# Mixer output product: its bank among the rotating PSUM buffers, the residual added by the vector engine, its matmuls regrouped

## The chip, the cores and the metric

One Trainium2 chip, one of its cores. The metric is the device time of one execution of the whole program in microseconds (us). Engines: PE is TensorE, DVE is VectorE, ACT is ScalarE, POOL is GpSimd, SP is the engine whose queue issues all DMAs of this kernel.

## The reference

An input of 4 sequences x 2048 tokens x 512 channels (f32) goes through three blocks, each added to the residual stream: a feed-forward block, a selective-scan mixer, and the feed-forward block again. The change lies in the mixer alone:

```python
xz = x_in @ W_in                       # 512 -> 2 x 1024, x_in is the centred input
x, z = jnp.split(xz, 2, axis=-1)
x = silu(depthwise_conv4(x) + conv_b)
Bm, Cm = jnp.split(x @ W_x, 2, axis=-1)          # 16 + 16 columns
delta = jax.nn.softplus(x @ W_dt + b_dt)
# per token: h = exp(delta * A) * h + delta * B * x ;  y = sum over 16 states of h * C
y = (y + x * D) * silu(z)
out = y @ W_out + residual             # 1024 -> 512
```

## The kernel before

The mixer works through 32 chunks of 256 tokens, eight for each of the four sequences. Channels lie on partitions in 8 blocks b of 128, and the 16 states in 4 groups g of 4, so a chunk has 32 units n = 4b + g. Every engine runs a loop body for chunk i over n = 0 to 31. What belongs to a unit is done in an order written out by hand: lists such as `OUT_AT` give, for each piece of work, the unit of which body it stands in. A value of 32 or more is a unit of the next chunk's body, and a negative one is a unit of the body before. Engines meet only at semaphores, so an engine may run ahead of another as far as the buffers let it.

In each unit POOL forms delta*B*x for four states (`mx_dbu`, L961), and multiplies half of the states by C (`mx_hp`, L942). ACT forms exp(delta*A) into one of three PSUM banks (`mx_ps_da`, L1120). DVE runs four scans (L1209) and multiplies the other half of the states by C (`mx_hc`, L1221). PE adds the states up with an identity (`mx_ps_y`, L1365 and L1375).

Beside this run the projections. The names that matter here, with the units of a body in which they stand:

- the input product of the chunk after next or the next one (PE, L1303) in n = 3, 7, 11, ... 31. ACT's first tap of the convolution (`first_tap`, L983) reads it one unit later, and DVE's three further taps (`conv`, L1175) follow in n = 0, 4, 8, ... 28.
- the gate product (PE, L1314) in n = 1, 5, 9, ... 29. It writes the PSUM bank that the taps of the unit before have just read, and waits for `s_cq`, which DVE's last tap raises.
- the product for delta (PE, L1332) in n = 0, 4, ... 28, read by ACT's `relu` two units later. Its result goes through exp and log (L1044) to POOL's `add_log` (L931).
- the product for B and C (`bc_product`, PE, L1323) in n = 22, copied out by ACT in n = 24, stored to DRAM, and spread over all partitions by SP in eight DMAs.
- the output product (`out_product`, PE, L1342). For each half j of the tokens it has four parts of two channel blocks; a part is four matmul instructions of 512 columns.

The B/C product and the output product share one PSUM bank, `ps_c`, that the PE never clears: all its matmuls have `start=False`. ACT writes zeros into it ahead of the B/C product (`clear_bc`, L1021), and the residual ahead of the output product (`residual`, L1010). After the output product ACT copies the bank into the tile `xo` (`copy_out`, L1015), from where SP stores it. In the last chunk alone DVE adds the residual while it evacuates (`last_residual`, L1200).

Of the kernel before, what the change touches and what calls it, by code (L numbers as in the profile page):

```python
# [14 lines left out]
F32 = mybir.dt.float32  # L15
F32R = mybir.dt.float32r
ALU = mybir.AluOpType
# [25 lines left out]
NM = 4  # L43
NL = 4
NA = 3
NP = 2
ROW = SEQ + PAD_L + PAD_R


# [634 lines left out]
def mixer_phase(nc, hT_pad, xs_in, ahead, w_dt, w_out, w_k, mu_r, mu_k, bc_dram, out):  # L684
# [8 lines left out]
    with ExitStack() as ctx:  # L693
# [3 lines left out]
        def sem(n):  # L697
            return ctx.enter_context(nc.semaphore(f"mx_{n}"))
# [20 lines left out]
        xo = sb("xo", [P, TJ, DM])  # L719

        ps_y = [ctx.enter_context(nc.psum_tensor(f"mx_ps_y{n}", [P, 512], F32)) for n in range(2)]
        ps_c = ctx.enter_context(nc.psum_tensor("mx_ps_c", [P, 512], F32))
        ps_da = [ctx.enter_context(nc.psum_tensor(f"mx_ps_da{n}", [P, SD, T], F32)) for n in range(NA)]
        ps_m = [ctx.enter_context(nc.psum_tensor(f"mx_ps_m{n}", [P, 512], F32)) for n in range(NP)]

# [36 lines left out]
        s_ya = sem("last_state_added")  # L762
        s_g = sem("gated")
        s_x = sem("xs_loaded")
        s_bz = sem("bc_cleared")
        s_ri = sem("residual_in_psum")
        s_o = sem("out_ready")
        s_out = ahead.s_x2
        s_rst = sem("state_zeroed")
# [3 lines left out]

        IN_AT = [NG * b - NU - 9 for b in range(ND)]
        GATE_AT = [NG * b - 11 for b in range(ND)]
        BC_AT, CLEAR = [-10], -1
        DT_AT = [NG * b - 8 for b in range(ND)]
        U_SILU_AT = [2 * NG * k - NU - 3 for k in range(ND // 2)]
        Z_SILU_AT = [2 * NG * k - 3 for k in range(ND // 2)]
        YG_AT = [NG * b + NG + 5 for b in range(ND)]  # L780
        OUT_AT = [NU - 6, NU - 2, NU + 2, NU + 7, NU + 11, NU + 14, NU + 15, NU + 18]
        OUT_PARTS = len(OUT_AT) // TJ
        LAST_OUT_AT = [24, 26]
        RES_AT = [NU - 7, NU + 9]
        EVAC_AT = [NU + 9, NU + 20]
        TAPS, ZCOPY, COPY = 1, 1, 2
        RELU, EXP, LOG, ADD = 2, 2, 3, 4
# [7 lines left out]
        def is0(i):  # L795
            return isinstance(i, int) and i == 0
# [16 lines left out]

        def in_bank(b):
            return ps_m[(b + 1) % 2]

        def over_chunks(eng, prologue, body, sequence=None, epilogue=None):

# [19 lines left out]
        def _(sp):  # L838
# [14 lines left out]
            def store_out(i):  # L853

                sp.wait_ge(s_o, TJ * (i + 1))
                sp.dma_start(out_v[i], xo[:, :, :]).then_inc(s_out, 16)

            def chunk(i, par, b_next, c_next):

                sp.wait_ge(s_pz, ND * (i + 1))  # L860
                if not (isinstance(i, int) and i + 2 > LAST):
                    load_hT(b_next, c_next, par)
                if not is0(i):
                    store_out(i - 1)
                    sp.wait_ge(s_out, 16 * i)
                    sp.dma_start(xo[:, :, :], xs_v[i]).then_inc(s_x, 16)
                store_bc(i + 1)
                sp.wait_ge(s_bcd, 16 * (i + 2))
                for g in range(NG):

                    sp.wait_ge(s_m1, NU * i + NU - NG + g + 1)
                    spread(g, bs, s_bl, 0)
                for g in range(NG):
                    sp.wait_ge(s_m2, NU * i + NU - NG + g + 1)
                    sp.wait_ge(s_pr, NU * i + NU - NG + g + 1)
                    spread(g, cs, s_cl, DS)

            load_hT(0, 1, 1)
            sp.dma_start(w_dt_sb[:, :, :], w_dt.rearrange("(f p) n -> p f n", p=P)).then_inc(s_wdt, 16)
# [95 lines left out]
        def _(act):  # L975
# [24 lines left out]
                act.wait_ge(s_zc, ND * c + (2 * k + 2))  # L1000
                A.activation(q, q, ACT.Silu).then_inc(s_zs, 2)

            def residual(c, j):

                act.wait_ge(s_x, 16 * (c + 1))
                if j == 0:
                    act.wait_ge(s_bc, 16 * (c + 2))
                else:
                    act.wait_ge(s_o, TJ * c + j)
                A.activation(ps_c[:, :], xo[:, j, :], ACT.Copy).then_inc(s_ri, 1)  # L1010

            def copy_out(c, j):

                act.wait_ge(s_po, TJ * c + (j + 1))
                A.activation(xo[:, j, :], ps_c[:, :], ACT.Copy).then_inc(s_o, 1)  # L1015

            def clear_bc(c):

                if not (isinstance(c, int) and c < 2):
                    act.wait_ge(s_o, TJ * (c - 1))  # L1020
                A.activation(ps_c[0:2 * DS, 0:T], w_x_sb[0:2 * DS, :, :].rearrange("p k n -> p (k n)"), ACT.Copy,  # L1021
                             scale=0.0).then_inc(s_bz, 1)

            def copy_bc(c):
                act.wait_ge(s_pb, c + 1)
                if not is0(c):
# [49 lines left out]
            def prologue():  # L1076
                act.wait_ge(s_wv, 16 * 6)
                A.preload_act_table_set("silu_and_others")
                for n in range(EARLIEST, 0):
                    for b, c in due_before(IN_AT, n, TAPS):  # L1080
                        first_tap(c, c, b)
                    if n == DT_AT[0] + RELU:
                        A.preload_act_table_set("natural_log_exp_and_others")
                    for b, c in due_before(DT_AT, n, RELU):
                        relu(c, b)
                    for b, c in due_before(GATE_AT, n, ZCOPY):
                        copy_z(c, c, b)
                    for b, c in due_before(BC_AT, n, CLEAR):
                        clear_bc(c)
                    for b, c in due_before(BC_AT, n, COPY):  # L1090
                        copy_bc(c)
                    for b, c in due_before(DT_AT, n, EXP):
                        exp_neg(c, b)
                    for b, c in due_before(DT_AT, n, LOG):
                        log(c, b)
                    if due_before(Z_SILU_AT, n):
                        A.preload_act_table_set("silu_and_others")
                    for k, c in due_before(U_SILU_AT, n):
                        silu_u(c, c, k)
                    for k, c in due_before(Z_SILU_AT, n):  # L1100
                        silu_z(c, c, k)
                    if due_before(Z_SILU_AT, n):
                        A.preload_act_table_set("natural_log_exp_and_others")

            def body(i, par):
                for n in range(NU):
# [23 lines left out]
                        keep(i - 1, NU + n - KEEP_LAG)  # L1130
                    for bb, s in due(GATE_AT, n, i, ZCOPY):
                        copy_z(i + s, (par + s) % 2, bb)
                    for bb, s in due(BC_AT, n, i, CLEAR):
                        clear_bc(i + s)
                    for bb, s in due(BC_AT, n, i, COPY):
                        copy_bc(i + s)
                    for j, s in due(EVAC_AT, n, i):
                        copy_out(i + s, j)
                    for j, s in due(RES_AT, n, i):
                        if not (isinstance(i, int) and i + s == LAST):  # L1140
                            residual(i + s, j)
                    for bb, s in due(DT_AT, n, i, EXP):
                        exp_neg(i + s, bb)
                    for bb, s in due(DT_AT, n, i, LOG):
# [17 lines left out]
        def _(dve):  # L1162
# [31 lines left out]
                dve.wait_ge(s_ya, ND * c + (b + 1))  # L1194
                V.tensor_tensor(q, ps_y[b % 2][:, 0:T], q, ALU.mult).then_inc(s_g, 1)

            def last_residual(j):
                dve.wait_ge(s_po, TJ * LAST + (j + 1))
                dve.wait_ge(s_x, 16 * (LAST + 1))
                V.tensor_tensor(xo[:, j, :], ps_m[j][:, :], xo[:, j, :], ALU.add).then_inc(s_o, 1)  # L1200

            def scan(i, n, half, k):
                b, g = divmod(n, NG)
# [36 lines left out]
            def finish(i, par, n):  # L1240

                for b, s in due(YG_AT, n, i):
                    add_last_state(i + s, b)
                for b, s in due(YG_AT, n, i):
                    gated(i + s, (par + s) % 2, b)

# [30 lines left out]
            def epilogue():  # L1277
                for n in range(NU):
                    for b in due_after(YG_AT, n):
                        with_skip(LAST, LAST % 2, b)  # L1280
                        add_last_state(LAST, b)
                        gated(LAST, LAST % 2, b)
                for j in range(TJ):
                    last_residual(j)

            over_chunks(dve, prologue, body, sequence, epilogue)

# [1 line left out]
        def _(pe):  # L1289
# [27 lines left out]

            def bc_product(c, cp):

                pe.wait_ge(s_bz, c + 1)  # L1320
                pe.wait_ge(s_u, ND * (c + 1))
                for k in range(ND):
                    ins = M.matmul(ps_c[0:2 * DS, 0:T], w_x_sb[:, k, :], u[:, cp, k, :],  # L1323
                                   start=False, stop=(k == ND - 1), skip_group_check=True)
                ins.then_inc(s_pb, 1)

            def dt_product(c, cp, b):
# [7 lines left out]

            def out_product(c, cp, j, bs):

                if bs[0] == 0:
                    pe.wait_ge(s_ri, TJ * c + (j + 1))
                pe.wait_ge(s_g, ND * c + (bs[-1] + 1))  # L1340
                for b in bs:
                    ins = M.matmul(ps_c[:, :], gy[:, cp, b, j * P:(j + 1) * P], w_out_sb[:, b, :],  # L1342
                                   start=False, stop=(b == ND - 1), skip_group_check=True)
                if bs[-1] == ND - 1:
                    ins.then_inc(s_po, 1)

# [47 lines left out]
            def body(i, par):  # L1394
                for n in range(NU):
# [2 lines left out]
                        for j in range(TJ):  # L1398
                            last_out_product(j, range(2 * k, 2 * k + 2))
                    for part, s in due(OUT_AT, n, i):  # L1400
                        if isinstance(i, int) and i + s == LAST:
                            continue
                        j, k = divmod(part, OUT_PARTS)
                        out_product(i + s, (par + s) % 2, j, range(ND // OUT_PARTS * k, ND // OUT_PARTS * (k + 1)))
                    for b, s in due(BC_AT, n, i):
# [109 lines left out]
```

## Time and profile before

| | |
|---|---|
| median of 3 runs | 5339.5 us (5339.06 to 5340.39) |
| profiled execution, its own time | 5339.06 us |
| its span in the trace | 5336.3 us |
| busy, share of the span | PE 98%, weight loads 79%, DVE 90%, POOL 77%, ACT 70% |

In the 40 slices of the span DVE, ACT and POOL step up in slice 6 or 7 and down again in slice 36 or 37: that stretch is the mixer, and outside of it the feed-forward blocks keep PE alone near 90% or above. Times in rows are microseconds from the start of the span; PE's matmuls are pipelined, so a long row of them is best measured from its start to the start of the row behind it.

### The profile page before, as it was taken

How to read it: one execution, taken by the hardware profiler on the slowest of the kernel's cores; microseconds unless marked ns; L12 is line 12 of the kernel's file. 1: busy time of each engine (PE TensorE's matmuls, PEld its weight loads, DVE VectorE, ACT ScalarE, POOL GpSimd, SP SyncE). 2: the span in 40 equal slices, each digit the busy share in tenths (PEclk: the TensorE clock that was granted, in tenths of full speed). 3: DMA queues.
4: the chain of work that ended last, by engine and by line, in shares of the span. 5: the costliest groups of instructions: out<-in, count | busy, mean ns of one | idle time of the engine just before them, and what ended most of it. 6: DMA issues, size and time to landing. Idle time of an engine off the chain costs nothing. (4 is left out here: it accounts for less than half of the span.)

```text
span 5336.3 us, 78977 instructions
## 1 busy us (share of the span) xinstructions
PE 5230.7 (98%) x22912; PEld 4235.9 (79%) x22912; DVE 4793.8 (90%) x8052; ACT 3733.2 (70%) x9340; POOL 4104.4 (77%) x2212
## 2 busy tenths in 40 slices
PE   8999989999999999999999999999999999979999
PEld 6777768888888888888878888888888888758887
DVE  6777679999999999999999999999999999976775
ACT  4656567777777777777777777777777777744443
POOL 1111069999999999999999999999999999941110
PEclk9999999999999999999999999999999999989999
DMA  2222221111111111111111111111111111111111
GB/s 81 91 75 87 91 107 44 45 51 55 54 49 44 45 45 45 45 45 45 49 50 48 45 49 52 56 53 45 44 44 45 44 45 45 60 53 58 63 48 47
DMA packets 137341, 291.35 MB, mean 55 GB/s; under 512 B 23280, under 2 KB 40688, under 8 KB 136944
## 3 DMA queue, kind: packets, MB, share of 16 engines
q1 hardware_dynamic: 136944, 286.75, 15.8%
q8 instruction: 165, 2.70, 0.2%
q14 instruction: 232, 1.90, 0.1%
HBM read 218.53 MB, written 68.18 MB: 54 GB/s over the span
## 5 line engine op out<-in xcount | busy, mean ns | idle before, releaser
L961 POOL TENSOR_TENSOR mx_dbu<-mx_bs,mx_du 128x1024 f32<-128x1024 f32 x1024 | 2408.5, 2362 | 32.9 <-POOL mx_du L954 21.9
L1120 ACT ACTIVATE mx_ps_da<-mx_dl,mx_a 128x256 f32<-128x256 f32 x4096 | 1776.4, 465 | 67.9 <-DVE mx_hp L1209 33.4
L1209 DVE TENSOR_TENSOR_SCAN mx_hp<-mx_ps_da,mx_hst,mx_dbu 128x256 f32<-128x256 f32 x2048 | 1504.4, 735 | 27.9 <-ACT mx_ps_da L1120 25.1
L1209 DVE TENSOR_TENSOR_SCAN mx_ps_da<-mx_ps_da,mx_hst,mx_dbu 128x256 f32<-128x256 f32 x2048 | 1416.8, 737 | 18.1 <-ACT mx_hst L1050 8.2
L942 POOL TENSOR_TENSOR mx_hp<-mx_hp,mx_cs 128x1024 f32<-128x1024 f32 (+1 forms) x576 | 1221.6, 2121 | 1.1 <-ACT mx_hst L1050 1.1
L1365 PE MATMUL mx_ps_y<-mx_hc,mx_ident 128*128 128x256 f32 x4096 | 1053.5, 380 | 0.0
L1375 PE MATMUL mx_ps_y<-mx_hp,mx_ident 128*128 128x256 f32 x3584 | 946.6, 381 | 14.6 <-POOL mx_hp L942 14.5
L1332 PE MATMUL mx_ps_m<-mx_u,mx_w_dt 128*128 128x256 f32 x4096 | 925.9, 379 | 0.2 <-issue 0.2
L1365 PEld LDWEIGHTS mx_ps_y<-mx_hc,mx_ident 128*128 128x128 f32 x4096 | 779.7, 190 | 106.9
L1332 PEld LDWEIGHTS mx_ps_m<-mx_u,mx_w_dt 128*128 128x128 f32 x4096 | 778.1, 190 | 106.4 <-issue 0.6
L1375 PEld LDWEIGHTS mx_ps_y<-mx_hp,mx_ident 128*128 128x128 f32 x3584 | 677.3, 190 | 194.2 <-issue 89.3
L1221 DVE TENSOR_TENSOR mx_hc<-mx_ps_da,mx_cs 128x512 f32<-128x512 f32 x1024 | 682.7, 667 | 15.2 <-PE mx_ps_y L1365 15.2
L1068 ACT ACTIVATE mx_hst<-mx_ps_da 128x2 f32<-128x2 f32 x1022 | 172.3, 169 | 659.3 <-DVE mx_hc L1221 658.1
L246 POOL TENSOR_TENSOR f_rstd<-f_ve,f_half 128x4 f32<-128x4 f32 x48 | 48.4, 1009 | 705.4 <-DVE f_ve L414 705.3
L1314 PE MATMUL mx_ps_m<-mx_hT,mx_w_in 128*128 128x256 f32 x2048 | 489.8, 381 | 17.5 <-DVE mx_u L1175 17.4
L1303 PE MATMUL mx_ps_m<-mx_hT,mx_w_in 128*128 128x259 f32 x2048 | 492.3, 383 | 7.3 <-PEq L59 5.2
L1303 PEld LDWEIGHTS mx_ps_m<-mx_hT,mx_w_in 128*128 128x128 f32 x2048 | 389.5, 190 | 107.0 <-issue 48.8
L1342 PE MATMUL mx_ps_c<-mx_w_out,mx_gy 128*128 128x512 f32 x992 | 466.1, 592 | 0.0
L1314 PEld LDWEIGHTS mx_ps_m<-mx_hT,mx_w_in 128*128 128x128 f32 x2048 | 384.8, 190 | 84.7 <-DVE mx_u L1175 31.5
L1175 DVE SCALAR_TENSOR_TENSOR mx_u<-mx_ps_m,mx_cw,mx_u 128x256 f32<-128x256 f32 x768 | 365.6, 476 | 45.9 <-ACT mx_u L983 27.2
L252 POOL TENSOR_TENSOR mx_w_in<-f_xhT 128x2048 f32<-128x2048 f32 x30 | 109.0, 3634 | 317.3 <-ACT f_xhT L302 317.3
L1342 PEld LDWEIGHTS mx_ps_c<-mx_w_out,mx_gy 128*128 128x128 f32 x992 | 188.5, 190 | 131.4 <-issue 118.6
(120 smaller groups left out, 6907.5 us busy)
## 6 DMA issues: line engine op xcount, KB each, us to landing
mx_bs<-bc_scratch SPq DMA_DIRECT2D x128, 512.0 KB, 3.6
mx_cs<-bc_scratch SPq DMA_DIRECT2D x128, 512.0 KB, 3.7
mx_hT<-hT_scratch SPq DMA_DIRECT2D x32, 518.0 KB, 4.1
hT_scratch<-f_h2T SPq DMA_DIRECT2D x16, 1024.0 KB, 8.3
mx_xo<-xs_scratch SPq DMA_DIRECT2D x32, 512.0 KB, 3.6
x_scratch<-mx_xo SPq DMA_DIRECT2D x32, 512.0 KB, 2.9
f_x<-in_L_attn_inp SPq DMA_DIRECT2D x12, 1024.0 KB, 6.2
xs_scratch<-f_x SPq DMA_DIRECT2D x12, 1024.0 KB, 4.3
```

The costliest lines, as they stand in the source:

```text
L942: G.tensor_tensor(h, h, cs[:, g:g + k, SD:SG, :], ALU.mult).then_inc(s_pr, k)
L961: G.tensor_tensor(dbu[:, n % NM], bs[:, g], bcast(du[:, b % 2, :], SG), ALU.mult).then_inc(s_m1, 1)
L1120: ins = A.activation(ps_da[DA_BANK[p]][:, k, :], dl[:, b % NL, :], ACT.Exp, scale=a_sb[:, b, s:s + 1])
L1175: V.scalar_tensor_tensor(out=q, in0=in_bank(b)[:, step:step + T], scalar=cw[:, step, b:b + 1], in1=q, op0=ALU.mult, op1=ALU.add).then_inc( ...
L1209: ins = V.tensor_tensor_scan(da if half == 0 else hp[:, n % NH, k, :], da, dbu[:, n % NM, s, :], hst[:, b, SG * g + s:SG * g + s + 1], ALU ...
L1221: V.tensor_tensor(hc[:, n % NC, :, :], ps_da[DA_BANK[2 * n]][:, :, :], cs[:, g, 0:SD, :], ALU.mult).then_inc(s_m2, 1)
L1303: ins = M.matmul(in_bank(b)[:, 0:TH], w_in_sb[:, f, b * P:(b + 1) * P], hT[cp][:, f, :], start=(f == 0), stop=(f == NB - 1))
L1314: ins = M.matmul(m_bank(b)[:, 0:T], w_in_sb[:, f, DI + b * P:DI + (b + 1) * P], hT[cp][:, f, PAD_L:PAD_L + T], start=(f == 0), stop=(f == ...
L1332: ins = M.matmul(m_bank(b)[:, 0:T], w_dt_sb[:, k, b * P:(b + 1) * P], u[:, cp, k, :], start=(k == 0), stop=(k == ND - 1))
L1342: ins = M.matmul(ps_c[:, :], gy[:, cp, b, j * P:(j + 1) * P], w_out_sb[:, b, :], start=False, stop=(b == ND - 1), skip_group_check=True)
L1365: ins = M.matmul(ps_y[b % 2][:, 0:T], ident[:, :], hc[:, n % NC, k, :], start=(g == 0 and k == 0), stop=False, skip_group_check=True)
L1375: ins = M.matmul(ps_y[b % 2][:, 0:T], ident[:, :], hp[:, n % NH, k, :], start=False, stop=(g == NG - 1), skip_group_check=True)
```

## The change

The bank `ps_c` becomes the third of the `ps_m` buffers (the number of banks stays 8). The B/C product and the output product begin with `start=True`, so ACT's clearing, its residual copy and its copy-out go. DVE adds the residual from `xo` to the bank in n = 9 and n = 20, between `add_last_state` and `gated` (in n = 20 between the second and third tap). The first two parts of the output product move from n = 26 and 30 of the same body to n = 2 and 3 of the next one; the third from n = 2 to n = 6, and the fourth stays in 7. In the DMA queue the store of `xo` moves behind the four spreads of B, and the load of the next residual behind the second spread of C, with its wait for the store ahead of that spread.

```diff
-NP = 2
+NP = 3
-        ps_c = ctx.enter_context(nc.psum_tensor("mx_ps_c", [P, 512], F32))
-        BC_AT, CLEAR = [-10], -1
+        BC_AT = [-10]
-        OUT_AT = [NU - 6, NU - 2, NU + 2, NU + 7, NU + 11, NU + 14, NU + 15, NU + 18]
+        OUT_AT = [NU + 2, NU + 3, NU + 6, NU + 7, NU + 11, NU + 14, NU + 15, NU + 18]
-        RES_AT = [NU - 7, NU + 9]
         EVAC_AT = [NU + 9, NU + 20]
+        ps_c = ps_m[2]
 # SP, chunk():
-                if not is0(i):
-                    store_out(i - 1)
-                    sp.wait_ge(s_out, 16 * i)
-                    sp.dma_start(xo[:, :, :], xs_v[i]).then_inc(s_x, 16)
                 store_bc(i + 1)
...
+                if not is0(i):
+                    store_out(i - 1)
                 for g in range(NG):
+                    if g == 1 and not is0(i):
+                        sp.wait_ge(s_out, 16 * i)
                     sp.wait_ge(s_m2, NU * i + NU - NG + g + 1)
                     sp.wait_ge(s_pr, NU * i + NU - NG + g + 1)
                     spread(g, cs, s_cl, DS)
+                    if g == 1 and not is0(i):
+                        sp.dma_start(xo[:, :, :], xs_v[i]).then_inc(s_x, 16)
 # ACT: residual, copy_out and clear_bc are gone, with their places in the body
 # DVE:
-            def last_residual(j):
-                dve.wait_ge(s_po, TJ * LAST + (j + 1))
-                dve.wait_ge(s_x, 16 * (LAST + 1))
-                V.tensor_tensor(xo[:, j, :], ps_m[j][:, :], xo[:, j, :], ALU.add).then_inc(s_o, 1)
+            def residual(c, j):
+                dve.wait_ge(s_po, TJ * c + (j + 1))
+                dve.wait_ge(s_x, 16 * (c + 1))
+                ps = ps_m[j] if isinstance(c, int) and c == LAST else ps_c
+                V.tensor_tensor(xo[:, j, :], ps[:, :], xo[:, j, :], ALU.add).then_inc(s_o, 1)
 # finish():
                 for b, s in due(YG_AT, n, i):
                     add_last_state(i + s, b)
+                for j, s in due(EVAC_AT, n, i):
+                    residual(i + s, j)
 # PE:
             def bc_product(c, cp):
-                pe.wait_ge(s_bz, c + 1)
+                if not (isinstance(c, int) and c < 2):
+                    pe.wait_ge(s_o, TJ * (c - 1))
...
-                                   start=False, stop=(k == ND - 1), skip_group_check=True)
+                                   start=(k == 0), stop=(k == ND - 1))
             def out_product(c, cp, j, bs):
-                if bs[0] == 0:
-                    pe.wait_ge(s_ri, TJ * c + (j + 1))
+                if bs[0] == 0 and j == 0:
+                    pe.wait_ge(s_bc, 16 * (c + 2))
+                elif bs[0] == 0:
+                    pe.wait_ge(s_o, TJ * c + j)
...
-                                   start=False, stop=(b == ND - 1), skip_group_check=True)
+                                   start=(b == 0), stop=(b == ND - 1), skip_group_check=True)
```

## Rows read from the trace of the kernel before

**Rows 1.** Busy time by engine, seven stretches of 500 us in the mixer, summed

```profile
sum 3500.00, PE 3495.29 PEld 2842.99 DVE 3411.02 ACT 2701.93 POOL 3437.29; mean PE 499.33 PEld 406.14 DVE 487.29 ACT 385.99 POOL 491.04
```

**Rows 2.** Waits, 2000 to 3000 us (eight chunks): us in total, times, longest

```profile
DVE mx_hp L1209 <- ACT mx_ps_da L1120: 6.5, 15, 0.6
DVE mx_hc L1221 <- PE mx_ps_y L1365: 3.9, 8, 0.5
ACT mx_u L983 <- PE mx_ps_m L1303: 47.3, 38, 2.5
POOL mx_dl L931 <- ACT mx_en L1044: 7.7, 10, 2.3
```

**Rows 3.** PE in order of time, units 25 to 29: start, length, instructions

```profile
2064.27 1.89 PE L1314 MATMUL mx_ps_m<-mx_hT,mx_w_in 128*128 128x256 f32 x8
...
2071.17 1.92 PE L1303 MATMUL mx_ps_m<-mx_hT,mx_w_in 128*128 128x259 f32 x8
...
2079.40 1.89 PE L1314 MATMUL mx_ps_m<-mx_hT,mx_w_in 128*128 128x256 f32 x8
```

**Rows 4.** PE in order of time, units 13 to 17 of the next body

```profile
2140.18 2.00 PE L1314 MATMUL mx_ps_m<-mx_hT,mx_w_in 128*128 128x256 f32 x8
...
2147.18 1.88 PE L1342 MATMUL mx_ps_c<-mx_w_out,mx_gy 128*128 128x512 f32 x4
2148.90 1.92 PE L1303 MATMUL mx_ps_m<-mx_hT,mx_w_in 128*128 128x259 f32 x8
...
2157.12 1.89 PE L1314 MATMUL mx_ps_m<-mx_hT,mx_w_in 128*128 128x256 f32 x8
```

**Rows 5.** PE in order of time, units 21 to 25 of that body

```profile
2172.25 1.89 PE L1314 MATMUL mx_ps_m<-mx_hT,mx_w_in 128*128 128x256 f32 x8
...
2175.80 3.64 PE L1323 MATMUL mx_ps_c<-mx_u,mx_w_x 128*32 128x256 f32 x16
...
2181.20 1.92 PE L1303 MATMUL mx_ps_m<-mx_hT,mx_w_in 128*128 128x259 f32 x8
...
2189.43 1.89 PE L1314 MATMUL mx_ps_m<-mx_hT,mx_w_in 128*128 128x256 f32 x8
```

**Rows 6.** DVE's taps in order of time, six of nine: units 24, 28, 12, 16, 20, 24

```profile
2061.47 1.50 DVE L1175 SCALAR_TENSOR_TENSOR mx_u<-mx_ps_m,mx_cw,mx_u 128x256 f32<-128x256 f32 x3
...
2076.82 1.50 DVE L1175 SCALAR_TENSOR_TENSOR mx_u<-mx_ps_m,mx_cw,mx_u 128x256 f32<-128x256 f32 x3
...
2138.62 1.50 DVE L1175 SCALAR_TENSOR_TENSOR mx_u<-mx_ps_m,mx_cw,mx_u 128x256 f32<-128x256 f32 x3
...
2154.32 1.50 DVE L1175 SCALAR_TENSOR_TENSOR mx_u<-mx_ps_m,mx_cw,mx_u 128x256 f32<-128x256 f32 x3
...
2169.70 1.50 DVE L1175 SCALAR_TENSOR_TENSOR mx_u<-mx_ps_m,mx_cw,mx_u 128x256 f32<-128x256 f32 x3
...
2186.63 1.50 DVE L1175 SCALAR_TENSOR_TENSOR mx_u<-mx_ps_m,mx_cw,mx_u 128x256 f32<-128x256 f32 x3
```

**Rows 7.** Groups of instructions by line: busy us, mean ns | idle before, releaser

```profile
L1221 DVE TENSOR_TENSOR mx_hc<-mx_ps_da,mx_cs 128x512 f32<-128x512 f32 x1024 | 682.7, 667 | 15.2 <-PE mx_ps_y L1365 15.2
...
L1015 ACT ACTIVATE mx_xo<-mx_ps_c 128x512 f32<-128x512 f32 x62 | 35.6, 575 | 0.0
...
L1200 DVE TENSOR_TENSOR mx_xo<-mx_ps_m,mx_xo 128x512 f32<-128x512 f32 x2 | 1.4, 691 | 1.4 <-PE mx_ps_m L1353 1.4
```

**Rows 8.** SP's queue in order of time: the spreads of B, then of C

```profile
2068.72 13.17 SPq L845 DMA_DIRECT2D mx_bs<-bc_scratch  x4
2082.85 12.72 SPq L845 DMA_DIRECT2D mx_cs<-bc_scratch  x4
```

**Rows 9.** The page's DMA issues: KB each, us from issue to landing

```profile
x_scratch<-mx_xo SPq DMA_DIRECT2D x32, 512.0 KB, 2.9
```

**Rows 10.** PE after a long wait: in brackets the idle time before it

```profile
734.78 3.52 PE L1314 MATMUL mx_ps_m<-mx_hT,mx_w_in 128*128 128x256 f32 x8 [4.30 <-DVE mx_u L1175]
...
2722.19 1.99 PE L1314 MATMUL mx_ps_m<-mx_hT,mx_w_in 128*128 128x256 f32 x8 [2.07 <-DVE mx_u L1175]
```

More of the change, by code:

```diff
@@ L764, in mixer_phase @@
         s_x = sem("xs_loaded")
-        s_bz = sem("bc_cleared")
-        s_ri = sem("residual_in_psum")
         s_o = sem("out_ready")
@@ L1001, in silu_z @@
                 A.activation(q, q, ACT.Silu).then_inc(s_zs, 2)
[L1003 to L1022, printed above, removed]
             def copy_bc(c):
@@ L1087, in prologue @@
                         copy_z(c, c, b)
-                    for b, c in due_before(BC_AT, n, CLEAR):
-                        clear_bc(c)
                     for b, c in due_before(BC_AT, n, COPY):
@@ L1132, in body @@
                         copy_z(i + s, (par + s) % 2, bb)
-                    for bb, s in due(BC_AT, n, i, CLEAR):
-                        clear_bc(i + s)
                     for bb, s in due(BC_AT, n, i, COPY):
                         copy_bc(i + s)
[L1137 to L1141, printed above, removed]
                     for bb, s in due(DT_AT, n, i, EXP):
@@ L1283, in epilogue @@
                 for j in range(TJ):
-                    last_residual(j)
+                    residual(LAST, j)
             over_chunks(dve, prologue, body, sequence, epilogue)
@@ L1400, in body @@
                     for part, s in due(OUT_AT, n, i):
-                        if isinstance(i, int) and i + s == LAST:
-                            continue
                         j, k = divmod(part, OUT_PARTS)
```

## The prediction, made before the changed kernel was run

> **What bounds the kernel now.** I read the busy table by stretches of the mixer first. The reader is to see that no engine has room to spare: of 500 us PE is busy 499.3, POOL 491.0 and DVE 487.3, and only ACT, with 386.0, has slack [rows 1]. So busy shares don't decide; who waits for whom does. In the table of waits, over eight chunks, ACT waits 47.3 us for PE's input product, DVE 6.5 us for ACT and 3.9 us for PE, POOL 7.7 us for ACT's log [rows 2]. ACT is the engine that waits most, so its own load sets nothing.
>
> Then I read the order of time on PE and DVE, because they hold each other. Gate product (PE, unit 4k+1) waits for DVE's taps of unit 4k; input product (PE, 4k+3) feeds ACT's first tap and so DVE's taps of unit 4k+4. I cut the chunk into eight steps, from one group of taps to the next, and take two numbers from each. *Late* is how long after the end of the taps the gate product starts. *Reach* is how long after it the input product ends.
>
> - Step 24: taps end at 2061.47 + 1.50 = 2062.97 [rows 6]; the gate starts at 2064.27, late 1.30; the input product ends at 2071.17 + 1.92 = 2073.09, reach 10.12 [rows 3]. DVE's step to the next taps is 2076.82 − 2061.47 = 15.35 [rows 6], PE's, gate to gate, 15.13 [rows 3]. It holds one part of the output product.
> - Step 12: late 2140.18 − 2140.12 = 0.06, reach 2150.82 − 2140.12 = 10.70, DVE's step 15.70, PE's 16.94 [rows 4, 6]. It holds two parts.
> - Step 20: late 2172.25 − 2171.20 = 1.05, reach 2183.12 − 2171.20 = 11.92, DVE's step 16.93, PE's 17.18 [rows 5, 6]. It holds the B/C product and no part.
>
> DVE's step is 15.35 as long as the reach stays small, and 15.35 + (reach − 10.35) beyond: 0.35 more at 10.70, 1.58 more at 11.92. That is the bound now: DVE's 15.35 in six of eight steps, PE's crowding in two. The sum is 6 x 15.35 + 15.70 + 16.93 = 124.73 us for a chunk.
>
> **The change part by part.**
>
> *ACT loses work.* Two copy-outs and two residual copies of about 0.58 us each [rows 7] and a smaller clearing go. What it hides behind: ACT arrives at the first tap and waits there for PE, 47.3 us in eight chunks [rows 2]. So this is worth 0. At most it gives back all that DVE waits for ACT and PE, (6.5 + 3.9) / 8 = 1.3 us a chunk.
>
> *DVE gains two adds a chunk.* The same instruction exists in the last chunk, 0.69 us long [rows 7]; the product of the same shape takes 0.67 [rows 7]. The end of a DVE instruction overlaps the start of the next, so I take 0.59 each, an estimate between 0 (if they fill gaps) and 0.69; it turns out below that the sum hardly depends on it. They fall in steps 8 and 16 (n = 9 and n = 20, ahead of the last tap), so those steps grow from 15.35 to 15.94.
>
> The Trainium skill (Perfetto Trace Analysis, Optimizing Scalar/DVE Operations) says that where DVE is saturated it may pay to move work to ScalarE; this change goes the other way, and DVE is at 97% here [rows 1]. By that rule alone the price would be the two adds, the second rival below.
>
> *PE's out parts are regrouped.* A part takes 2148.90 − 2147.18 = 1.72 us [rows 4]. Now steps 24, 28, 0, 4 and 8 hold one part each, 12 two and 16 one. Afterwards 24 and 28 hold none, 0 and 4 two each, 8 one, 12 two, 16 one. PE's step with none is 15.13 − 1.72 = 13.41, with two 16.85 (16.94 where the gate had to wait). The reach beyond the lateness is 10.12 − 1.30 = 8.82 with one part, 7.10 with none, 10.54 with two (10.64 in step 12, after a wait), 11.92 − 1.05 = 10.87 with the B/C product.
>
> PE can't use the freed time in steps 24 and 28: its gate product waits for DVE's taps, and late can't fall below 0.06. So I go through the chunk with: late of the next step = late + PE's step − DVE's step, not below 0.06.
>
> - 24: late 1.30, DVE 15.35, PE 13.41, so PE waits 0.70 us. 28: late 0.06, DVE 15.35, PE waits 1.94.
> - 0: late 0.06, reach 10.70, DVE 15.70, PE 16.94. 4: late 1.30, reach 11.84, DVE 16.84, PE 16.85.
> - 8: late 1.31, reach 10.13, DVE 15.94, PE 15.13. 12: late 0.50, reach 11.04, DVE 16.04, PE 16.85.
> - 16: late 1.31, DVE 15.94, PE 15.13. 20: late 0.50, reach 11.37, DVE 16.37, PE 17.18, which leads back to 1.31.
>
> The sum is 15.35 + 15.35 + 15.70 + 16.84 + 15.94 + 16.04 + 15.94 + 16.37 = 127.53, that is 2.80 us more than 124.73. The price of DVE's adds has no share in it: with 0 instead of 0.59 steps 8 and 16 are shorter, the lateness is carried on, and steps 12 and 20 grow by as much. From unit 1 to unit 25 PE is never idle and paces DVE; in steps 24 and 28 DVE paces PE.
>
> *Waits on PE.* The waits on ACT's clearing and residual go; PE shows no idle time there, so 0. In their place the second half's first part (n = 11) waits for DVE's add of n = 9. Taps end unit 8 on DVE, a unit takes 15.35 / 4 = 3.8 us, and the add closes the next one, so it ends some 4.5 us after the taps. PE gets there later: from gate to input product are 2071.17 − 2064.27 = 6.90 us with one part [rows 3], so 5.18 without it, and it starts 1.31 late, which makes 6.5. Hidden with 2 us to spare. Were it not, the B/C product, the input product and all of PE would stand behind it. The B/C product's wait for the add of n = 20 is behind the gate product, which waits for the same unit's third tap: 0. `start=True` in place of a cleared bank: 0, the instructions are the same.
>
> *SP.* The four spreads of B are issued until 2068.72 + 13.17 = 2081.89, those of C from 2082.85 on [rows 8]. The store fits into that gap (0.4 us to issue), and lands at about 2082.3 + 2.9 = 2085.2 [rows 9]. The second spread of C now waits for it, but goes out only about (12.72 − 0.4) / 3 = 4.1 us after the first, at 2086.9. So 0, with 1.7 us to spare. If it were late, the spread of C for group 1 and POOL's and DVE's products with it would be. Afterwards the residual's load has eight units of time until n = 9.
>
> *Where it counts.* Bodies 1 to 30 have the full pattern; body 0 has no output product of a chunk before, body 31 no next chunk, so I put both at 0. 30 x 2.80 = 84 us. The profiled execution took 5339.06 us, of which 5336.3 are its span; 5339.1 + 84 = 5423 us. Its time is the lowest of the three runs, and their median is 0.4 us above.
>
> **The rivals.**
>
> - *Only DVE's adds count.* If PE's crowding is soaked up somewhere (buffers that I don't see), DVE pays 2 x 0.59 a chunk: 31 x 1.18 = 37, 5376 us. For it: DVE is nearly full [rows 1]. Against: step 12 shows what two parts cost.
> - *Both add up.* 2.80 + 1.18 = 3.98 a chunk, 30 x 3.98 = 119, 5458 us. This needs DVE to start each step from its own late end with no slack left.
> - *Faster.* ACT's relief lets the exponentials arrive earlier, and DVE's waits of 1.3 us a chunk vanish [rows 2]: 31 x 1.3 = 40, 5299 us. It decides if ACT's wait at the first tap, and not PE's lateness, is a result of ACT's own load. Against it: PE's work alone, from gate 1 to gate 25, is 98.1 us for six steps of DVE that have 92.1.
> - *Nothing happens*, 5339 us: the gains on ACT and the crowding on PE cancel.
> - *PE's clock.* After 4.30 us of idle time eight matmuls took 3.52 us instead of 1.89, after 2.07 us they took 1.99 [rows 10]. The new waits (0.70 and 1.94) are on the safe side. If one of them still dropped the clock, each chunk would pay at least 1.6 us more (3.52 − 1.89): 30 x 4.4 = 132, 5471 us. The Trainium skill (TensorE: Matmul & The Clock Gate, Why this matters for your kernels) warns of idle gaps in the middle of a kernel in the same sense; the two rows agree.
>
> **How the numbers follow.** PE-paced crowding 0.62, adds alone 0.12, both 0.10, clock 0.03, nothing 0.06, faster 0.07. The likeliest has a range of its own. If ACT's relief moves the knee of the reach by up to 1 us, late at 24 is 2.3 and PE idles 1.0 less: 1.8 a chunk, 5393 us. If PE pays more for each wait, 3.6 a chunk, 5447 us. The range of 8 in 10 takes in the adds alone and most of both together: 5370 to 5455. A change within 0.2% (11 us) can't be told from none here; faster by more 0.07, within 0.07, slower 0.86.
>
> **What would show it.** In the profile after, PE's gate product should wait for DVE's tap (L1175) about 2.6 us a chunk, nearly all at units 29 and 1; now it hardly does. ACT's first tap should wait longer for PE at units 8 and 16, and DVE's wait for `mx_ps_da` should appear at unit 8, the largest, and at 16. The step of DVE at 4 should be near 16.8, those at 24 and 28 unchanged at 15.35. POOL should be idle 2 to 3 us a chunk more. The prediction is wrong if PE's gate products show no wait, if steps 0 and 4 stay near 15.4, or if a DMA or DVE's add shows up as what PE waits for.

## The result, and the profile after

| | before | after |
|---|---|---|
| median, us | 5339.94 (4 runs) | 5426.95 (5426.66 to 5429.24, 4 runs) |
| span of the profiled execution, us | 5336.3 | 5426.0 |
| ratio | 1 | 1.0164 (95% interval 1.0146 to 1.0181) |

The change makes the kernel slower by 87 us. First the busy time by stretches, the same seven as in [rows 1]:

```profile
sum 3500.00, PE 3430.59 PEld 2786.01 DVE 3363.38 ACT 2570.19 POOL 3360.03; mean PE 490.08 PEld 398.00 DVE 480.48 ACT 367.17 POOL 480.00
```

PE was busy 499.3 of 500 us, now it is 490.1. DVE was busy 480.5 where it was 487.3, although it got more work: a chunk takes longer now, so fewer of them fit into the stretch. Per chunk DVE's busy time rose, from about 121.6 to 122.5 us (the shares times 124.8 and 127.52 us). So all engines wait more. The waits of the stretch 2000 to 3000 us, to be held against [rows 2] (us in total, times, longest):

```profile
DVE mx_hp L1181 <- ACT mx_ps_da L1098: 24.5, 32, 2.0
ACT mx_u L984 <- PE mx_ps_m L1277: 77.3, 48, 3.2
POOL mx_dl L932 <- ACT mx_en L1024: 27.8, 34, 2.3
PE mx_ps_m L1288 <- DVE mx_u L1146: 17.8, 14, 3.3
```

The first three grew: DVE's from 6.5 to 24.5, ACT's from 47.3 to 77.3, POOL's from 7.7 to 27.8. The fourth is PE's gate product waiting for DVE's taps, and it tells where the time went. PE's gate products (L1288) of one chunk in order of time, from unit 25 to unit 25 of the next body, with the idle time before them in brackets:

```profile
2095.36 1.89 PE L1288 MATMUL mx_ps_m<-mx_hT,mx_w_in 128*128 128x256 f32 x8
...
2109.45 2.00 PE L1288 MATMUL mx_ps_m<-mx_hT,mx_w_in 128*128 128x256 f32 x8 [0.52 <-DVE mx_u L1146]
...
2124.82 2.00 PE L1288 MATMUL mx_ps_m<-mx_hT,mx_w_in 128*128 128x256 f32 x8 [1.69 <-DVE mx_u L1146]
...
2141.76 1.89 PE L1288 MATMUL mx_ps_m<-mx_hT,mx_w_in 128*128 128x256 f32 x8
...
2158.61 1.89 PE L1288 MATMUL mx_ps_m<-mx_hT,mx_w_in 128*128 128x256 f32 x8
...
2173.73 1.89 PE L1288 MATMUL mx_ps_m<-mx_hT,mx_w_in 128*128 128x256 f32 x8
...
2190.57 1.89 PE L1288 MATMUL mx_ps_m<-mx_hT,mx_w_in 128*128 128x256 f32 x8
...
2205.70 1.89 PE L1288 MATMUL mx_ps_m<-mx_hT,mx_w_in 128*128 128x256 f32 x8
...
2222.88 1.89 PE L1288 MATMUL mx_ps_m<-mx_hT,mx_w_in 128*128 128x256 f32 x8
```

The brackets stand at units 29 and 1 and nowhere else. Behind the second one no wait is marked to the end: gate to gate 16.94, 16.85, 15.12, 16.84, 15.13 and 17.18 us. The other side of it, DVE's taps in the same time (six of nine: units 24, 28, 0, 4, 8, 24; compare [rows 6]) and DVE's wait for ACT in steps 4 and 12:

```profile
2092.55 1.50 DVE L1146 SCALAR_TENSOR_TENSOR mx_u<-mx_ps_m,mx_cw,mx_u 128x256 f32<-128x256 f32 x3
...
2107.90 1.50 DVE L1146 SCALAR_TENSOR_TENSOR mx_u<-mx_ps_m,mx_cw,mx_u 128x256 f32<-128x256 f32 x3
...
2123.26 1.50 DVE L1146 SCALAR_TENSOR_TENSOR mx_u<-mx_ps_m,mx_cw,mx_u 128x256 f32<-128x256 f32 x3
...
2138.96 1.50 DVE L1146 SCALAR_TENSOR_TENSOR mx_u<-mx_ps_m,mx_cw,mx_u 128x256 f32<-128x256 f32 x3
...
2153.90 0.75 DVE L1181 TENSOR_TENSOR_SCAN mx_hp<-mx_ps_da,mx_hst,mx_dbu 128x256 f32<-128x256 f32 x1 [1.36 <-ACT mx_ps_da L1098]
...
2155.80 1.50 DVE L1146 SCALAR_TENSOR_TENSOR mx_u<-mx_ps_m,mx_cw,mx_u 128x256 f32<-128x256 f32 x3
...
2185.86 0.75 DVE L1181 TENSOR_TENSOR_SCAN mx_hp<-mx_ps_da,mx_hst,mx_dbu 128x256 f32<-128x256 f32 x1 [0.73 <-ACT mx_ps_da L1098]
...
2220.07 1.50 DVE L1146 SCALAR_TENSOR_TENSOR mx_u<-mx_ps_m,mx_cw,mx_u 128x256 f32<-128x256 f32 x3
```

From 2092.55 to 2220.07 are 127.52 us. Most chunks of this trace have that length; of before, most have 124.78 to 124.87. The wait of 1.36 us is named after ACT, but ACT itself had just waited 2.60 us at its first tap for PE's input product:

```profile
2152.33 0.56 ACT L984 ACTIVATE mx_u<-mx_ps_m,mx_cb,mx_cw 128x256 f32<-128x256 f32 x1 [2.60 <-PE mx_ps_m L1277]
```

A reader who stops at the first name would relieve ACT, which is what this change did.

The residual's add on DVE, at unit 20, stands between the taps:

```profile
2203.14 0.98 DVE L1146 SCALAR_TENSOR_TENSOR mx_u<-mx_ps_m,mx_cw,mx_u 128x256 f32<-128x256 f32 x2
2204.04 0.68 DVE L1172 TENSOR_TENSOR mx_xo<-mx_ps_m,mx_xo 128x512 f32<-128x512 f32 x1
2204.64 0.47 DVE L1146 SCALAR_TENSOR_TENSOR mx_u<-mx_ps_m,mx_cw,mx_u 128x256 f32<-128x256 f32 x1
```

With it the taps take 2204.64 + 0.47 − 2203.14 = 1.97 us, 0.47 more than elsewhere. With all ends of taps read so, the steps from the trace stand beside the forecast:

| step | 24 | 28 | 0 | 4 | 8 | 12 | 16 | 20 | sum |
|---|---|---|---|---|---|---|---|---|---|
| forecast, us | 15.35 | 15.35 | 15.70 | 16.84 | 15.94 | 16.04 | 15.94 | 16.37 | 127.53 |
| measured, us | 15.35 | 15.36 | 15.70 | 16.84 | 15.75 | 16.22 | 15.84 | 16.46 | 127.52 |
| late at its start, measured | 1.31 | 0.05 | 0.06 | 1.30 | 1.31 | 0.68 | 1.30 | 0.59 | |

### The profile page after: what moved, and what is told of

The parts are those of the page before. It is cut to its first block and busy times, and to the rows that moved or that the text cites. A ratio compares the mean times of both kernels' runs of the same rounds, so it can differ in the third digit from the quotient of the medians.

```text
span 5426.0 us, 78894 instructions
## 1 busy us (share of the span) xinstructions
PE 5245.9 (97%) x22912; PEld 4241.1 (78%) x22912; DVE 4827.3 (89%) x8114; ACT 3653.4 (67%) x9184; POOL 4105.3 (76%) x2212
## 5 line engine op out<-in xcount | busy, mean ns | idle before, releaser
L1288 PE MATMUL mx_ps_m<-mx_hT,mx_w_in 128*128 128x256 f32 x2048 | 497.8, 386 | 86.8 <-DVE mx_u L1146 86.8
L1288 PEld LDWEIGHTS mx_ps_m<-mx_hT,mx_w_in 128*128 128x128 f32 x2048 | 386.8, 191 | 165.7 <-DVE mx_u L1146 113.7
L1319 PE MATMUL mx_ps_m<-mx_w_out,mx_gy 128*128 128x512 f32 x992 | 466.2, 592 | 0.0
L984 ACT ACTIVATE mx_u<-mx_ps_m,mx_cb,mx_cw 128x256 f32<-128x256 f32 x256 | 143.1, 559 | 306.8 <-PE mx_ps_m L1277 306.8
```

What stands on the lines that cost most here:

```text
L1288: ins = M.matmul(m_bank(b)[:, 0:T], w_in_sb[:, f, DI + b * P:DI + (b + 1) * P], hT[cp][:, f, PAD_L:PAD_L + T], start=(f == 0), stop=(f == ...
```

## The experiments

Each was timed in rounds with the kernel before on the same chip. The ratios are to it, with 95% intervals; such an interval is 10 to 18 us wide, so differences of a few us between two runs are read from the traces and not from the medians. Steps and lengths of chunks are read from each run's trace, as above.

**1. The regrouping alone.** The kernel before, with nothing changed but the list of places:

```diff
-        OUT_AT = [NU - 6, NU - 2, NU + 2, NU + 7, NU + 11, NU + 14, NU + 15, NU + 18]
+        OUT_AT = [NU + 2, NU + 3, NU + 6, NU + 7, NU + 11, NU + 14, NU + 15, NU + 18]
```

> The kernel before with only the eight places of the output parts changed; ACT still clears, copies the residual and copies out, the DMA queue is as it was. Theory (PE's crowding): the whole loss is here, a chunk of 127.5 us where it was 124.8, so 5339 + 30 x 2.8 = 5423 us, PE's gate products wait for DVE's taps about 2.6 us a chunk. Rival (DVE's adds): nothing is added to DVE, so 5339 us. Rival (both add up): between the two.

Measured 5421.7 us (before 5340.0), ratio 1.0153 (1.0139 to 1.0167). Most chunks last 127.5 us, and PE waits for the taps as in the changed kernel (waits of the stretch 2000 to 3000 us):

```profile
PE mx_ps_m L1314 <- DVE mx_u L1175: 15.0, 14, 1.7
ACT mx_u L983 <- PE mx_ps_m L1303: 83.5, 48, 2.6
```

82 of the 87 us are the order of PE's work and nothing else. DVE has no add here outside of the last chunk.

**2. All but the regrouping.** The changed kernel with the old list (and with the skip of the last chunk that it needs). It shares its runs of before with 1, 3 and 4.

```diff
-        OUT_AT = [NU + 2, NU + 3, NU + 6, NU + 7, NU + 11, NU + 14, NU + 15, NU + 18]
+        OUT_AT = [NU - 6, NU - 2, NU + 2, NU + 7, NU + 11, NU + 14, NU + 15, NU + 18]
```

> The changed kernel with the output parts back in their old places; DVE adds the residual, ACT is relieved, the DMA queue is the new one. Theory: almost all of the loss is gone. By the steps of the changed kernel's trace the add costs 0.40 us in step 8 and nothing in step 16, which makes 125.15 us for a chunk, 30 x 0.4 = 12 us over before: 5352 us, 5358 at most. Rival (DVE's adds at full price, 1.18 us a chunk): 5376 us. Rival (ACT's relief is worth something): at or below 5339 us.

Measured 5349.0 us, ratio 1.0017 (1.0008 to 1.0026), and 125.1 to 125.2 us for most chunks. Nine us are left: PE is not late enough to hide the add in step 8, where late is 0.43 at its start and 0.06, the floor, at its end (read in a chunk of 125.12 us). (The expectation took the add of unit 20 for free, since it went by starts of taps. By ends it costs 0.47 us in step 16, which step 20 gives back. The sum is the same.) ACT's relief brings nothing that shows.

**3. One part back.** The changed kernel with `NU - 6` in place of the first `NU + 2`.

> The changed kernel with one of the two early parts back in n = 26; the parts of the first half stand in n = 26, 3 (next body), 6, 7. Theory: the steps are 15.35 x 3, 15.70 (step 4), 15.75, 16.22, 15.35, 16.96, in sum 126.0 us, half of the loss: 5378 us; PE waits at units 29 and 1 for about 1 us in sum. A rival in which each moved part costs its own 1.72 us would give 5427 - 30 x 1.72 = 5375 us for this one, and with both back 5324 us, which the run with all parts in their old places tells apart.

Measured 5376.8 us, ratio 1.0069 (1.0055 to 1.0083), 126.00 us for a chunk. The steps are as expected but for steps 16 and 20, where the add falls as in run 2. PE waits at unit 1 alone, 0.73 us by the brackets; at unit 29 it is still 1.1 us late and doesn't wait. The rival of 1.72 us for each moved part would give 5375 us here, which this run can't tell apart; it fails on run 2, where it wants 5324 us and 5349 were measured. The loss follows the number of parts taken from steps 24 and 28: 9 us with none, 37 with one, 87 with two.

**4. The parts spread.** The changed kernel with both parts of the first half back, and the second half moved from 11, 14, 15, 18 to 11, 12, 14, 18:

```diff
+        OUT_AT = [NU - 6, NU - 2, NU + 2, NU + 7, NU + 11, NU + 12, NU + 14, NU + 18]
```

> The changed kernel with the output parts at n = 26, 30, 2, 7 for the first half and at 11, 12, 14, 18 for the second: no step but 8 and 20 has more than one part's work, and step 8 is the one in which DVE has its add. Theory: late never falls to the floor, PE is never idle, and the chunk is the sum of PE's work, 124.8 us: 5341 us, no difference to before. Rival (DVE's adds cost 0.4 to 1.2 us a chunk wherever PE stands): 5352 to 5376 us. Rival (ACT's relief can still be cashed in once PE is smooth): below 5330 us.

Measured 5335.9 us, ratio 0.9993 (0.9984 to 1.0002): no difference to before that the interval lets one claim. Most chunks last 124.78 us, and PE's late stays above the floor in every step of them. The busy table of the seven stretches:

```profile
sum 3500.00, PE 3495.76 PEld 2849.62 DVE 3434.61 ACT 2637.62 POOL 3438.62; mean PE 499.39 PEld 407.09 DVE 490.66 ACT 376.80 POOL 491.23
```

DVE is busier than before by 3.4 of 500 us [rows 1], and it costs nothing, because the time is PE's: 124.8 us of matmuls without a marked wait. While PE's work takes what it takes here, no order of the parts should get below that; none was tried that did. It beats the change by 91 us and only ties with before.

**5. DVE's adds doubled.** A second add of the same size behind each, into the bank that is free by then, with a weight tile as its input:

```diff
-                V.tensor_tensor(xo[:, j, :], ps[:, :], xo[:, j, :], ALU.add).then_inc(s_o, 1)
+                V.tensor_tensor(xo[:, j, :], ps[:, :], xo[:, j, :], ALU.add)
+                V.tensor_tensor(ps[:, :], ps[:, :], w_out_sb[:, 0, :], ALU.add).then_inc(s_o, 1)
```

> The changed kernel with a second add of the same size behind each residual add on DVE (it reads the bank and a weight tile and writes the bank, which is free by then; the output stays as it is). Theory: from gate 1 to gate 25 PE paces DVE, so DVE's added 2 x 0.59 us are taken from its waits: 5427 us, unchanged. Rival (the adds have a price of their own): 31 x 1.18 = 37 us more, 5464 us.

Measured 5455.4 us, ratio 1.0213 (1.0196 to 1.0230), 28 us more than the changed kernel and near the rival's 5464. But the chunks of the trace last 127.74 us, only 0.2 more. The rest lies ahead of the first: DVE's wait for the weight tile stood at the head of its program, and the first B/C product starts at 716.9 us in place of 697.2. So the run tested two things at once, and it was run again with the wait at the add:

```diff
+                dve.wait_ge(s_wo, 16)
```

> The changed kernel with the second add on DVE as in the run before, but DVE's wait for the weight tile stands at the add and no longer ahead of the mixer, where it had delayed the start by 17 us. Theory (PE paces DVE, the adds are taken from its waits), corrected by the steps of that run's trace (127.74 us a chunk instead of 127.52): 5427 + 31 x 0.22 = 5434 us. Rival (the adds have a price of their own): 5464 us.

Measured 5435.4 us, ratio 1.0177 (1.0160 to 1.0194), 8 us over the changed kernel for two more adds per chunk. At DVE's 0.59 each they would be 37 us. Most chunks last 127.70 to 127.75 us, so some 6 of the 8 us are the 0.2 us a chunk. The taps and gate product of unit 20 show where these come from. First two taps, then the last tap, which now has two adds ahead of it:

```profile
2205.03 0.97 DVE L1146 SCALAR_TENSOR_TENSOR mx_u<-mx_ps_m,mx_cw,mx_u 128x256 f32<-128x256 f32 x2
...
2207.11 0.48 DVE L1146 SCALAR_TENSOR_TENSOR mx_u<-mx_ps_m,mx_cw,mx_u 128x256 f32<-128x256 f32 x1
```
```profile
2207.64 2.00 PE L1290 MATMUL mx_ps_m<-mx_hT,mx_w_in 128*128 128x256 f32 x8
```

The gate product starts 2207.64 − 2207.59 = 0.05 us after the last tap: in the changed kernel late is 0.59 here, now it is at the floor, and so it is in step 12 (0.09 for 0.68). The second adds used up PE's lateness. That still more work on DVE would count in full from here on is what the rule of the steps says; no run tried it.

**6. ACT's load given back.** The changed kernel with seven small activations a chunk on ACT, three in n = 9 and four in n = 20:

```diff
+                    for k in {9: range(3), 20: range(3, 7)}.get(n, ()):
+                        act.wait_ge(s_bcd, 16 * i + 16)
...
+                        A.activation(bc[:, :], w_x_sb[0:2 * DS, :, :].rearrange("p k n -> p (k n)"), ACT.Copy,
+                                     scale=0.0).then_inc(s_load, 1)
```

> The changed kernel with ACT's old load given back: three small activations (0.36 us each) in n = 9 and four in n = 20 of each body, 2.5 us a chunk, which write a tile that nobody needs then. Theory: ACT waits for PE at the first tap anyway, so 5427 us, unchanged. Rival (ACT's relief bought back a part of the loss): up to 31 x 1.3 = 40 us more.

Measured 5434.9 us, ratio 1.0175 (1.0158 to 1.0192). The instructions took 0.41 us each, 2.9 us a chunk. Most chunks last 127.52 us as without them. In the profiled execution the excess stands in three chunks. The second chunk that begins a new sequence lasts 139.6 us where the changed kernel has 133.6: there DVE clears the states and waits for ACT, 8.4 us where the changed kernel waits 3.6:

```profile
DVE mx_hst L1217 <- ACT mx_hst L1050: 8.4, 1, 8.4
```

The third such chunk lasts 132.2 us in place of 129.1, and one inside the last sequence 129.5 in place of 127.8. Those two aren't ACT's: run 7, which has no load on ACT, shows the same two lengths. In both runs PE's gate product ran slow behind its wait in these chunks. For the latter chunk, the changed kernel, this run and run 7:

```profile
4431.16 2.00 PE L1288 MATMUL mx_ps_m<-mx_hT,mx_w_in 128*128 128x256 f32 x8 [1.93 <-DVE mx_u L1146]
...
4438.10 3.63 PE L1296 MATMUL mx_ps_m<-mx_hT,mx_w_in 128*128 128x256 f32 x8 [1.93 <-DVE mx_u L1154]
...
4433.50 3.65 PE L1286 MATMUL mx_ps_m<-mx_hT,mx_w_in 128*128 128x256 f32 x8 [1.92 <-DVE mx_u L1144]
```

That is PE's clock, and the last section comes back to it. So in the chunk ACT's load is worth 0. At one of the three borders between sequences it may be worth up to 6 us, seen in one trace; that ACT's load is the cause there is not shown.

**7. The DMA queue in its old order.** The changed kernel with the store and the residual's load ahead of the B/C store and the spreads.

```diff
+                if not is0(i):
+                    store_out(i - 1)
+                    sp.wait_ge(s_out, 16 * i)
+                    sp.dma_start(xo[:, :, :], xs_v[i]).then_inc(s_x, 16)
                 store_bc(i + 1)
```

> The changed kernel with the DMA queue in its old order: store of the output, wait, load of the residual, all ahead of the store and the spreads of B and C. Theory: the queue's order cost nothing, 5427 us. Rival (the store, which lands after 5.6 instead of 2.9 us in the new order, holds up the second spread of C): faster than 5427 us.

Measured 5431.7 us (5422.2 to 5432.7), ratio 1.0163 (1.0146 to 1.0180), the same as the changed kernel within the intervals, and 127.52 us for a chunk. The queue's order costs nothing that shows.

**8. The same work behind the input product.** The changed kernel with the second and fourth part one unit later. In n = 3 and 7 they stand ahead of the step's input product, in n = 4 and 8 behind it, in the same step.

```diff
-        OUT_AT = [NU + 2, NU + 3, NU + 6, NU + 7, NU + 11, NU + 14, NU + 15, NU + 18]
+        OUT_AT = [NU + 2, NU + 4, NU + 6, NU + 8, NU + 11, NU + 14, NU + 15, NU + 18]
```

> The changed kernel with the second and fourth output part one unit later, n = 4 and 8 instead of 3 and 7, that is behind the input product of their step instead of ahead of it. Theory: steps 0 and 4 become short (15.35 and 15.47), but PE's lateness is carried on and paid in steps 8 and 12 (16.85 each), so that the chunk stays at 127.5 us: 5427 us. Rival (what costs is that two parts stand ahead of the input product): steps 0 and 4 lose 0.35 and 1.5 us and nothing comes back, 30 x 1.8 = 55 us less, 5372 us.

Measured 5428.3 us, ratio 1.0165 (1.0148 to 1.0182), and 127.50 us a chunk. The taps of units 0, 4, 8, 12 and 16:

```profile
2123.51 1.49 DVE L1146 SCALAR_TENSOR_TENSOR mx_u<-mx_ps_m,mx_cw,mx_u 128x256 f32<-128x256 f32 x3
...
2138.89 1.49 DVE L1146 SCALAR_TENSOR_TENSOR mx_u<-mx_ps_m,mx_cw,mx_u 128x256 f32<-128x256 f32 x3
...
2154.33 1.50 DVE L1146 SCALAR_TENSOR_TENSOR mx_u<-mx_ps_m,mx_cw,mx_u 128x256 f32<-128x256 f32 x3
...
2159.11 0.69 DVE L1193 TENSOR_TENSOR mx_hc<-mx_ps_da,mx_cs 128x512 f32<-128x512 f32 x1 [1.35 <-PE mx_ps_y L1342]
...
2171.53 1.50 DVE L1146 SCALAR_TENSOR_TENSOR mx_u<-mx_ps_m,mx_cw,mx_u 128x256 f32<-128x256 f32 x3
...
2188.01 1.50 DVE L1146 SCALAR_TENSOR_TENSOR mx_u<-mx_ps_m,mx_cw,mx_u 128x256 f32<-128x256 f32 x3
```

Steps 0 and 4 are short (15.38 and 15.44), and steps 8 and 12 pay for it (17.20 and 16.48). The sum stays. The wait in step 8 is even another one, for PE's sum of states in place of ACT: where a late PE is felt depends on what stands in its order, how much it costs does not.

## The prediction's steps against the runs

**Size and sign.** Forecast 5423 us, measured 5427; forecast 2.80 us for a chunk of the full pattern, measured 127.52 − 124.78 = 2.74. 30 x 2.74 = 82 us, which is what the regrouping alone costs as a whole (run 1). The 5 us between run 1 and the full change are less than the intervals leave open. In the profiled execution of the changed kernel (5428.6 us) a part of what goes beyond the 82 us can be named: three times PE's clock fell behind a wait, and eight matmuls took 3.42, 3.21 and 3.38 us to the start of the next ones in place of 1.83, together 4.5 us more (last section). The sum had nothing for that.

**What bounds the kernel before.** The forecast of before was 124.73 us, with DVE's 15.35 in six of eight steps as the bound. Five of these steps were taken over from step 24 and not read. The chunk whose rows are shown lasts 2186.63 − 2061.47 = 125.16 us [rows 6], 0.43 more: its step 4 takes 15.67. The usual chunk has 124.78, so the sum was near by some luck in the choice. And the bound was named wrong in part: PE's own steps add up to 6 x 15.13 + 16.85 + 17.18 = 124.81 us, and a chunk of run 4 lasts 124.78 with more work on DVE. The two engines were both at their limit, and PE's was the one that no order of the parts removed.

**PE can't use the freed time.** Right: waits at units 29 and 1 alone, 0.52 + 1.69 us by the brackets; forecast 0.70 and 1.94. The forecast counts from start to start, while a bracket counts from the end that the row gives to the matmul before, some 0.2 us later. Run 3 shows the dose. That these waits are on the safe side for PE's clock was wrong in part: behind the one at unit 1 the clock fell in one chunk of the changed kernel (last section). The rival of the clock had a chance of 0.03 and a price for every chunk; it came true in one chunk of thirty.

**PE paces DVE from unit 1 to 25.** Right: the steps of PE there are within 0.01 us of the forecast, and runs 5 and 8 show that neither more work on DVE nor another order inside the stretch changes the sum by more than 0.2 us. Run 8 shows that the link isn't the input product alone, as the prediction's rule of the reach has it. It happened to be the first to be felt in both kernels.

**DVE's adds.** Their price in the chunk was right (0), but two sizes were off: 0.59 us was taken for each, and the trace gives 0.40 in step 8 (15.75 against 15.35) and 0.47 in step 16. The first stands between `add_last_state` and `gated`. Without an add, `gated` starts 0.10 us after the end of the instruction before it, while most of DVE's instructions start some 0.08 us ahead of that end; the add fills this gap. The forecast of steps 8, 12, 16 and 20 was off by 0.1 to 0.2 us each, with changing sign, because lateness carries the difference on. The Trainium skill (Perfetto Trace Analysis, Optimizing Scalar/DVE Operations) says that moving work off a saturated DVE may make sense. DVE was at 97% here, and the price of giving it two adds more was the 9 us of run 2, and 0 in run 4.

**ACT's relief.** Right: 0 in the chunk (run 6). The prediction didn't look at the borders between sequences; at one of them DVE's wait for ACT was 4.8 us longer with the load, in one trace.

**The DMA queue.** The cost was right (0, run 7), the margin was wrong. The store was taken to land after 2.9 us. It takes 5.6, and the residual's load 5.0 where it was 3.6. Run 7, with the old order, has 2.9 and 3.7 again, so it is the place in the queue, beside the spreads:

```profile
mx_xo<-xs_scratch SPq DMA_DIRECT2D x32, 512.0 KB, 5.0
x_scratch<-mx_xo SPq DMA_DIRECT2D x32, 512.0 KB, 5.6
```
```profile
2113.22 0.40 SPq L854 DMA_DIRECT2D x_scratch<-mx_xo  x1
2113.91 4.84 SPq L843 DMA_DIRECT2D mx_cs<-bc_scratch  x2
2118.95 0.39 SPq L877 DMA_DIRECT2D mx_xo<-xs_scratch  x1
```

By the duration from the other place in the queue the second spread had 1.7 us to spare; with 5.6 it has none, and the queue waits for the store in 18 chunks, 0.7 us at most. Between 900 and 4600 us no wait of PE, DVE, ACT or POOL is put down to a DMA.

## What to carry to other kernels

When two engines hold each other at every few microseconds, cut the loop into the steps between these points. For each step write down both engines' work and how late one is. Work that is taken out of a step where the other engine sets the pace is not saved, and the same work put into a step where this engine sets it is paid in full. So, in this kernel, a list of places was good when no step let PE, the engine nearest to its limit, run dry (run 4). The name of a wait is the last link of a chain: look at what the named engine itself waited for before relieving it.

## What the runs showed of the hardware

PE's clock was not only a matter of the length of one wait. In the prediction 2.07 us of idle time stood as harmless. Here are gate products of the changed kernel behind a wait. Those at 1740 and 3793 us stand where a new sequence begins; the other three are the gate product of unit 1 inside a sequence, with the wait that the change brings into every chunk:

```profile
1740.65 3.59 PE L1288 MATMUL mx_ps_m<-mx_hT,mx_w_in 128*128 128x256 f32 x8 [3.70 <-DVE mx_u L1146]
...
2124.82 2.00 PE L1288 MATMUL mx_ps_m<-mx_hT,mx_w_in 128*128 128x256 f32 x8 [1.69 <-DVE mx_u L1146]
...
2252.70 2.00 PE L1288 MATMUL mx_ps_m<-mx_hT,mx_w_in 128*128 128x256 f32 x8 [2.04 <-DVE mx_u L1146]
...
3279.67 3.59 PE L1288 MATMUL mx_ps_m<-mx_hT,mx_w_in 128*128 128x256 f32 x8 [2.06 <-DVE mx_u L1146]
...
3793.37 2.00 PE L1288 MATMUL mx_ps_m<-mx_hT,mx_w_in 128*128 128x256 f32 x8 [3.29 <-DVE mx_u L1146]
```

Eight matmuls take 2.00 us or 3.59, and the length of the wait alone doesn't tell which: 3.59 after waits of 3.70 and 2.06, but 2.00 after 2.04 and after 3.29. Two stretches by the view of windows (columns as in [rows 1], then granted clock, DMA share, GB/s):

```profile
3280.00:3290.00 10.00, 10.00 (x32) 7.07 (x31) 9.90 (x18) 5.11 (x16) 9.84 (x7) 0.83 0.18 63
...
3793.00:3803.00 10.00, 9.63 (x37) 6.98 (x38) 9.89 (x18) 5.80 (x18) 8.98 (x7) 1.00 0.18 55
```

The granted clock was 0.83 in the first, so for a part of it the clock stood at 1.2 in place of 2.4 GHz, and 1.00 in the second. The fall at 3279 us cost its chunk 1.7 us: it lasts 129.58 us, the one with the gate product at 2252 us 127.89. In most chunks the wait at unit 1 is 1.66 to 1.69 us, and in none of the traces did the clock fall behind one of these. In two or three chunks of a trace it is 1.9 to 2.1 us. The six traces that have such longer waits inside a sequence (the changed kernel, both runs of 5, and runs 6, 7 and 8) show 16 of them, and behind 8 the clock fell. So the usual wait that this change brings in did PE's clock no harm in any trace, and the few longer ones did in half of the cases. What decides between the two outcomes at the same length, and why these chunks wait longer, stays open.

A store of 512 KB took 5.6 us beside the spreads and 2.9 us ahead of them in the queue (run 7), so a transfer's duration belongs to its place.
